# Cross-attention queries contracted in row chunks of 64 and 32, with PSUM laid out anew

**Trace summary.** How to read it: one execution, slowest core, us unless ns; L and a number is a source line. 1 busy time by engine, 2 the same in 40 slices (tenths; PEclk the granted TensorE clock), 3 DMA queues, 4 the chain that set the end, 5 groups by cost and what they waited for, 6 DMA issues and landing times.

```text
span 354.6 us, 14288 instructions
## 1 busy us (share of the span) xinstructions
PE 322.7 (91%) x5988; PEld 273.5 (77%) x5988; DVE 278.3 (78%) x581; ACT 161.5 (46%) x359; POOL 173.9 (49%) x224
## 2 busy tenths in 40 slices
PE   8988998889899986799999999999999999998771
PEld 8777877767777555789888988988898898887550
DVE  1599876777775444889999999989998999997854
ACT  1554353344353665343364356336436534633341
POOL 1354444344425077255556566555655755464532
PEclk9999999999999999989999999999999999999896
DMA  4440633533431115451232133023213302321000
GB/s 129 135 104 10 187 110 108 162 95 113 144 93 33 59 46 118 106 138 39 54 91 61 35 91 92 21 72 91 61 35 91 82 18 71 76 53 27 16 18 30
DMA packets 21809, 27.61 MB, mean 78 GB/s; under 512 B 7473, under 2 KB 17265, under 8 KB 21745
## 3 DMA queue, kind: packets, MB, share of 16 engines
q1 hardware_dynamic: 21312, 26.61, 28.5%
q10 hardware_dynamic: 432, 0.08, 0.1%
HBM read 12.53 MB, written 4.19 MB: 47 GB/s over the span
## 4 chain that ended last, share of the span: by engine, by line
PE 74%; issue 9%; DVE 6%; DMA 5%; POOL 3%; ACT 2%; SPq 0%; POOLq 0%; DVEq 0%; ACTq 0%
PE bank L953 16%; PE bank L1031 16%; PE quad L974 10%; PE bank L775 6%; PE quad L988 4%; PE quad L1004 4%; DMA xall<-x 3%; PE bank L940 3%; PE quad L810 2%; PE bank L791 2%; PE quad L826 2%; PE bank L837 2%; PE bank L767 2%; POOL sd L292 1%; PE quad L875 1%
## 5 line engine op out<-in xcount | busy, mean ns | idle before, releaser
L299 POOL TENSOR_TENSOR pn<-pe,ri 128x512 f32<-128x512 f32 (+1 forms) x32 | 46.4, 1449 | 57.3 <-DVE ri L1186 57.3
L292 POOL TENSOR_TENSOR sd<-sm,mx 128x512 f32<-128x512 f32 (+1 forms) x32 | 46.4, 1450 | 47.5 <-DVE mx L1178 47.5
L1031 PE MATMUL bank<-wvo,ctxo 128*128 128x256 f32 x256 | 62.7, 393 | 1.9 <-ACT ctxo L658 1.6
L1031 PEld LDWEIGHTS bank<-wvo,ctxo 128*128 128x128 f32 x256 | 47.3, 194 | 8.4 <-ACT ctxo L658 2.3
L974 PE MATMUL quad<-kall,qq 64*64 64x64 f32 x2048 | 35.4, 225 | 5.5 <-issue 5.5
L974 PEld LDWEIGHTS quad<-kall,qq 64*64 64x64 f32 x2048 | 33.0, 140 | 7.7 <-issue 6.1
L679 ACT ACTIVATE hsq<-late 128x256 f32<-128x256 f32 x16 | 6.7, 418 | 66.7 <-DVE late L1165 66.7
L775 PE MATMUL bank<-xt,wqkv 128*128 128x128 f32 x256 | 32.8, 281 | 1.5 <-issue 0.9
L953 PE MATMUL bank<-qct,wq_latent 96*128 96x128 f32 x256 | 34.0, 276 | 0.0
L1182 DVE TENSOR_REDUCE rs<-pe 128x16 f32<-128x512 f32 (+2 forms) x33 | 30.2, 915 | 4.1 <-ACT pe L559 3.8
L775 PEld LDWEIGHTS bank<-xt,wqkv 128*128 128x128 f32 x256 | 29.8, 191 | 3.2 <-ACT xt L547 1.0
(11 more groups left out here) (125 smaller groups left out, 613.9 us busy)
## 6 DMA issues: line engine op xcount, KB each, us to landing
q_sw<-q_sin SPq DMA_DIRECT2D x64, 128.0 KB, 2.3
xall<-x SPq DMA_DIRECT2D x16, 128.0 KB
x_dram<-x SPq DMA_DIRECT2D x16, 128.0 KB
qq<-w_o SPq DMA_DIRECT2D x4, 512.0 KB, 5.2
xall<-x_dram SPq DMA_DIRECT2D x16, 128.0 KB, 2.3
out<-res SPq DMA_DIRECT2D x16, 128.0 KB, 2.1
kall<-kall SPq DMA_DIRECT2D x8, 128.0 KB, 2.3
wqkv<-w_qkv_t SPq DMA_DIRECT2D x3, 256.0 KB, 5.4
```

Source lines behind the costliest of these rows:

```text
L292: eng.tensor_tensor(heads_in(sd, p, width, half), heads_in(sm, p, width, half), mx[:, p, some, None].to_broadcast([P, some.stop - some.sta ...
L299: eng.tensor_tensor(heads_in(pn, p, width, half), heads_in(pe, p, width, half), ri[:, p, some, None].to_broadcast([P, some.stop - some.sta ...
L1031: final = eng.matmul(b_y, ctxo[:, p, h, :], wvo[:, h, :], start=h == 0, stop=h == HP - 1)
```

**Old kernel.**

| | before |
|---|---|
| median of 3 runs | 358.84 us (358.6 to 359.12) |
| the profiled execution | 356.51 us, span 354.6 us |
| TensorE matmul busy | 322.7 us (91%) |
| VectorE busy | 278.3 us (78%) |
| ScalarE busy | 161.5 us (46%) |
| GpSimd busy | 173.9 us (49%) |
| granted TensorE clock, mean | 0.981 |

**Reference program.**

```python
q_c = q @ W_dq                                   # 256 -> QC = 96
q_nope = (q_c @ W_uq)                            # 16 heads of 128
q_rope = _rope((q_c @ W_qr), lq)                 # 16 heads of 64, halves swapped and rotated
kv_c = kv @ W_kvc                                # 256 -> 64
k_nope, v, k_rope = kv_c @ W_uk, kv_c @ W_uv, _rope(kv_c @ W_kr, lk)
scores = (q_nope @ k_nope + q_rope @ k_rope) * scale      # masked to a window, softmax
out = (attn @ v) @ W_o
```

**Modification.** The 96 rows of the latent query are split in a chunk of 64 rows and one of 32. Pairs lie in all four banks, two in each; two chunks of 64 rows, for different banks, stand in different row halves of TensorE, and four chunks of 32 rows in its four row quarters. The query weights and `qct` lie in SBUF in matching places, so ScalarE copies each in five pieces, where it was one. Both kinds of queries use the same four banks, so each kind is written when the other has been read whole. All other results move to other banks, and their waits with them; the contexts are copied in two halves in all steps. VectorE multiplies all 8 pairs in one instruction for the sines (first) and one for the cosines; `add_rope` stands ahead of `window_b`, and layernorms of a tile stand one step earlier.

```diff
-            def queries(t, p, kind, groups):
+            def queries(t, p, kind):
                 w = (wq_rope, wq_latent)[kind]
-                eng.wait_ge(b_qc, t + 1)
-                for g in groups:
-                    if kind == 0:
-                        need(eng, b_q_lat, 2 * t + g - 1)
-                    else:
-                        eng.wait_ge(b_q_parts, 2 * t + g + 1)
-                    for h in range(4):
-                        final = eng.matmul(bank[g][:, h * P:(h + 1) * P], w[:, 4 * g + h, :], qct[:, p, :],
-                                          start=True, stop=True)
-                    final.then_inc(b_q_ps, 1)
+                if kind == 0:
+                    eng.wait_ge(b_qc, t + 1)
+                    need(eng, b_q_lat, t)
+                    if t == 0:
+                        eng.wait_ge(kvn_out, 1)
+                        eng.wait_ge(products, 9)
+                else:
+                    eng.wait_ge(b_q_parts, 2 * t + 2)
+                for g in range(2):
+                    for n in (0, 2, 1, 3):
+                        r = rows[n // 2]
+                        eng.matmul(bank[n][:, P * g:P * g + P], w[r, 2 * n + g, :], qct[r, p, 0, :], start=True, stop=False)
+                    for n in range(4):
+                        q = slice(32 * n, 32 * n + 32)
+                        final = eng.matmul(bank[n][:, P * g:P * g + P], w[q, 4 - 4 * (n // 2) + g, :], qct[q, p, 1, :],
+                                          start=False, stop=True)
+                final.then_inc(b_q_ps, 1)
...
             def q_c(t, p):                                  # ScalarE
                 eng.wait_ge(b_qc_ps, t + 1)
-                need(eng, b_q_ps, 4 * (t - 1))
-                eng.activation(qct[:, p, :], b_qcp, ACT.Copy).then_inc(b_qc, 1)
+                need(eng, b_q_ps, 2 * (t - 1))
+                eng.activation(qct[:, p, 0, :], b_qcp(t), ACT.Copy)
+                for n in range(4):
+                    chunk = 64 - 32 * (n // 2)
+                    final = eng.activation(qct[32 * n:32 * n + 32, p, 1, :], b_qcp(t)[chunk:chunk + 32, :], ACT.Copy)
+                final.then_inc(b_qc, 1)
...
             def scores_b(t, p):
-                need(eng, b_c, t - 1)
+                need(eng, c_x2, t - 1)
+                eng.wait_ge(b_qc, upto(t + 2))
+                need(eng, b_c, 2 * (t - 2) + 1)
...
-            def rope_queries(t, p, g):
-                eng.wait_ge(b_q_ps, 4 * t + g + 1)
-                need(eng, b_s_ps, t - 1)
-                need(eng, q_swapped, 64 * t)
-                src = bank[g][:, :].rearrange("p (h q) -> p h q", q=N)
-                for dst, table in ((qq[:, p, 1, 4 * g:4 * g + 4, :], cos_t), (q_sin[:, 4 * g:4 * g + 4, :], sin_q)):
-                    final = eng.tensor_tensor(...)
-                final.then_inc(b_q_parts, 1)
+            def rope_queries(t, p, part):
+                if part == 0:
+                    eng.wait_ge(b_q_ps, 2 * t + 1)
+                    need(eng, q_swapped, 64 * t)
+                    dst, table = q_sin[:, :, :], sin_q
+                else:
+                    need(eng, b_s_ps, t - 1)
+                    dst, table = qq[:, p, 1, :, :], cos_t
+                eng.tensor_tensor(dst.rearrange("p (n h) (b q) -> p n (h b) q", n=4, b=BPT),
+                                  banks[:, :, 0:E].rearrange("p n (h q) -> p n h q", q=N),
+                                  table[:, None, None, :].to_broadcast([P, 4, 4, N]), ALU.mult).then_inc(b_q_parts, 1)
...
             def swap_halves(t):
-                eng.wait_ge(b_q_parts, 2 * t + 2)
+                eng.wait_ge(b_q_parts, 2 * t + 1)
...
             step_b of VectorE
                 if live(i - 2):
                     largest(i - 2, p)
                     quantise(i - 2, p)
+                if live(i + 3):
+                    standardise(i + 3, 1 - p, xall[:, i + 3, :], mv, rstd, xh, b_rstd, b_xt_ps, i + 2, b_xh)
+                if live(i + 1):
+                    add_rope(i + 1, 1 - p)
                 if i == -1:
                     window_b()
-                if live(i + 1):
-                    add_rope(i + 1, 1 - p)
```

More of the change, by code:

```diff
@@ L92, in sem @@
             return ctx.enter_context(nc.semaphore(name))
-        bank = [ctx.enter_context(nc.psum_tensor(f"bank{i}", [P, 512], F32)) for i in range(4)]
+        banks = ctx.enter_context(nc.psum_tensor("banks", [P, 4, 512], F32))
+        bank = [banks[:, i, :] for i in range(4)]
         quad = ctx.enter_context(nc.psum_tensor("quad", [P, 4, 512], F32))
@@ L344, in load_weights @@
                 if i == 2:
-                    for s in range(2):
-                        eng.dma_start(wq_rope[:, :, R * s:R * (s + 1)], w_qr_pairs[s]).then_inc(in_cross_w, 16)
+                    eng.dma_start(wq_rope[0:64, 0:4, :], w_qr_pairs[0:64, 0:4, :]).then_inc(in_cross_w, 16)
+                    eng.dma_start(wq_rope[64:96, 4:8, :], w_qr_pairs[64:96, 4:8, :]).then_inc(in_cross_w, 16)
+                    eng.dma_start(wq_rope[96:P, 4:8, :], w_qr_pairs[0:32, 4:8, :]).then_inc(in_cross_w, 16)
+                    for n in range(4):
+                        place, chunk = 4 - 4 * (n // 2), 64 - 32 * (n // 2)
+                        eng.dma_start(wq_rope[32 * n:32 * n + 32, place:place + 2, :],
+                                      w_qr_pairs[chunk:chunk + 32, 2 * n:2 * n + 2, :]).then_inc(in_cross_w, 16)
                 if i == 3:
                     eng.dma_start(wk[:, :, 0:KVC], w_kvc.rearrange("(k p) c -> p k c", p=P)).then_inc(in_cross_w, 16)
-                    eng.dma_start(wdq[:, :, :], w_dq.rearrange("(k p) c -> p k c", p=P)).then_inc(in_cross_w, 16)
+                    eng.dma_start(wdq[:, :, 0:QC], w_dq.rearrange("(k p) c -> p k c", p=P)).then_inc(in_cross_w, 16)
+                    eng.dma_start(wdq[:, :, QC:P], w_dq[:, 0:P - QC].rearrange("(k p) c -> p k c", p=P)).then_inc(in_cross_w, 16)
                     eng.dma_start(wkvc_t[:, :], w_kvc_t).then_inc(in_cross_w, 16)
@@ L629, in product_out @@
                 elif kind == "queries":
-                    out_t, src = wq_latent[:, 2 * g:2 * g + 2, :].rearrange("q h c -> q (h c)"), src[0:QC, 0:4 * KVC]
+                    for q, rows_from, place in (((0, 64), (0, 64), 2 * g), ((32 * g, 32 * g + 32), (64, 96), 4)) if g < 2 else (
+                            ((64, 96), (64, 96), 2 * g), ((96, P), (0, 32), 2 * g), ((32 * g, 32 * g + 32), (32, 64), 0)):
+                        final = eng.activation(wq_latent[q[0]:q[1], place:place + 2, :].rearrange("q h c -> q (h c)"),
+                                               src[rows_from[0]:rows_from[1], 0:4 * KVC], ACT.Copy)
+                    final.then_inc(products, 1)
+                    return
                 else:
@@ L651, in q_c, with contexts, queries_latent_out @@
                 eng.wait_ge(b_qc_ps, t + 1)
-                need(eng, b_q_ps, 4 * (t - 1))
-                eng.activation(qct[:, p, :], b_qcp, ACT.Copy).then_inc(b_qc, 1)
-            def contexts(t, p):
-                eng.wait_ge(b_c_ps, t + 1)
-                need(eng, b_y_ps, t - 1)
[L658 to L672, removed]
+                need(eng, b_q_ps, 2 * (t - 1))
[4 more added lines that the diff above has]
+                final.then_inc(b_qc, 1)
+            def contexts(t, p, half):
+                eng.wait_ge(b_c_ps, 2 * t + 1 + half)
+                need(eng, b_y_ps, t - 1)
+                src = quad[:, 0:2, 0:E] if half else quad[:, 2:4, 0:E]
+                eng.activation(ctxo[:, p, 4 * half:4 * half + 4, :].rearrange("p (h odd) t -> p odd h t", odd=2),
+                               src.rearrange("p odd (h t) -> p odd h t", h=2), ACT.Copy).then_inc(b_c, 1)
+            def queries_latent_out(t, p):
+                eng.wait_ge(b_q_ps, 2 * t + 2)
                 need(eng, b_s_ps, t - 1)
-                eng.activation(qq[:, p, 0, 4 * g:4 * g + 4, :].rearrange("p h t -> p (h t)"), bank[g][:, :], ACT.Copy).then_inc(b_q_lat, 1)
+                eng.activation(qq[:, p, 0, :, :].rearrange("p (n h) t -> p n (h t)", n=4), banks[:, :, 0:E], ACT.Copy).then_inc(b_q_lat, 1)
             def squares(t, p):
@@ L700, in step_end @@
                     squares(i - 2, p)
-                    contexts(i - 1, 1 - p)
+                    contexts(i - 1, 1 - p, 0)
+                    contexts(i - 1, 1 - p, 1)
                     exps(i, p, N, CROSS_SCALE, end_diff, b_norm, b_exp, 1)
@@ L707, in step_end @@
                     p_t(i - 1, 1 - p, 1)
-                    contexts_of(i - 1, 1 - p, 0)
-                    contexts_of(i - 1, 1 - p, 1)
+                    contexts(i - 1, 1 - p, 0)
+                    contexts(i - 1, 1 - p, 1)
                     squares(i - 2, p)
@@ L721, in step_b @@
                     return
+                if i == -2:
+                    key_rows_out(0)
+                if live(i + 2):
+                    x_t(i + 2, p, b_xt_ps, b_qc_ps, b_xt, b_t)
+                if i == -2:
```

(134 more changed lines are left out.)

75 lines of the change are left out of this document (43 added, 32 removed).

**Forecast.** The prediction took TensorE and VectorE together to set the cross step. From 358.84 us it took 2.5 (steps) and 3.5 (start), added 0.5 (copies) and took 0.5 (tail): about 352.8 us, range 348 to 357.5.

**Effect.** Slower: a run takes 9.1% more time than it did.

The changed kernel takes 387.83 us (386.76 to 390.44, 4 runs) beside 358.72 us for the kernel before (a fourth run added to its three): a ratio of 1.0908, with a 95% interval of 1.0851 to 1.0965. It is slower by 29 us.

What follows compares the result with a forecast made beforehand.

Steps and rivals of the forecast that it cites:

- TensorE saves up to 0.98 us a step: Cross part, both query kinds: eight contractions over 96 rows become six slots, so a step loses at best 0.98 us.
- VectorE sets the step at 12.25 us: Cross steps: two wider products take 2.28 us instead of 2.44; the step falls from 12.41 us, 2.5 us over some 14.
- The five copies cost 0.5 us: Near the turn of the parts: five ScalarE copies instead of one per query product and query chunk add 0.5 us.
- The start gives 3.5 us: Start of the cross part: the addition of swapped halves no longer stands behind the window waiting for ScalarE, saving 3.5 us.
- The tail gives 0.5 us: End of the kernel: contexts copied in halves save 0.5 us.
- The strongest way to slower, 362 us: Scores await residual addition, second queries both products: 0.4 us VectorE stall a step, no start gain; chance of slower 0.13.

**Why the prediction was wrong.**

The main cause: the contraction in chunks of 64 and 32 rows did not shorten TensorE's work, it lengthened it, since each change of chunk width cost about 0.2 us; and its further copies lengthened a chain on ScalarE that TensorE then waited for. With the 96-row contraction and the single copies put back, and all banks left as changed, the kernel took 373.15 us: 14.7 of the 29 us. With the contraction put back but the latent query still copied in five pieces it took 380.74 us; so, taken away in this order, 7.1 us belong to the chunks (with the copies of the query products in pieces, which went with them) and 7.6 us to the copies. The undisturbed step shows the same: 14.11 us as changed, 13.21 without the chunks, 12.77 without the copies too, 12.40 before.

The rest lies in the new layout of PSUM, the memory that TensorE writes. Two orders of work that it had taken away, half of the latent queries behind the weighing and the latent copy ahead of the first exponentials, gave 6.1 us when put back (14.2 us over the kernel before became 8.1, at 364.26 us). What causes the last 8.1 us was not isolated; in the trace 4.5 us of it lie in the steps and 4.75 us in the end.

- **TensorE saves up to 0.98 us a step.** The prediction took this from eight contractions that become six slots, a slot being the chunks that stand side by side. This step failed first. That such a slot costs one contraction was right: six slots of 32-row chunks took 1.55 us where eight full contractions take 1.79. But I took the overlap from the scores, which have one chunk shape throughout, and put the change between shapes at nothing. With 64, 32, 64, 32 rows the eight queries took 2.15 us, with one change less 1.94 us: 0.2 us for every change. Four of them eat more than the two slots saved (2 x 0.22 us). Instead of 0.98 us less, the two kinds of queries took 0.7 us more a step. The Trainium skill, TensorEngine Tiling (Array Packing), section Tiling Modes, says that a change of the tiling mode drains TensorE; the trace agrees in that every change cost, and gives the price, 0.2 us.
- **VectorE sets the step at 12.25 us.** The prediction let its four products become two wider ones, and the step follow. It got them, but stopped setting anything: in 65 us it was busy for 54.79 us, where it had been for 60.84, and stood 1.0 us a step for the rope queries. The step became 14.1 us, by a loop of queries, scores, transposes and weighing on TensorE and then five pieces of work on ScalarE. With the exponentials ahead of the copies on ScalarE, and the feed-forward copy ahead of the latent queries, the step was 13.66 us. The sum for VectorE itself was off too: the four products do not follow one another but stand in two pairs with other work between (at 250.09 and 250.70, then at 252.34 and 252.94 us).
- **The five copies cost 0.5 us.** The four further copies of the latent query cost 7.6 us, measured with the full contraction; the pieces of the query products were not measured alone. I looked at ScalarE's share of busy time (46%) and not at where the copies stand in its list: ahead of the exponentials, the latent queries and the feed-forward copy that TensorE needs to go on. The Trainium skill, TensorEngine Tiling (Array Packing), section Performance Considerations, warns that copying PSUM out may become the bottleneck once packing has made TensorE four times as fast; no run here shows that, since the 7.6 us were measured with the contraction not packed.
- **The start gives 3.5 us.** I followed the first scores, which came 0.65 us earlier. From the first to the second scores 14.60 us passed instead of 8.58: both query kinds now use the same banks, the next tile's queries wait for the latent copy, and that stood behind the first exponentials. TensorE stood 4.11 us for it, and its granted clock then averaged 0.53 for 9 us, where the kernel before had 0.83. With this copy ahead of the exponentials, and half of the latent queries moved behind the weighing, in the kernel with the full contraction, 9.28 us passed instead of 13.21.
- **The tail gives 0.5 us.** It lost 2.6 us (33.6 after the start of the last scores, 31.0 before). In it the transposes waited 4.25 us for VectorE's reading of the feed-forward result in their bank; that this wait is the cause was not shown.
- **The strongest way to slower, 362 us.** The prediction named the residual addition and the undivided second kind of queries, by waits of the scores and of that kind. The side was right, the waits were not: from 180 to 350 us the scores waited 0.3 us in all, and the second kind 0.2 us. What the undivided second kind did was to leave TensorE nothing to do while the contexts were copied, 0.37 us a step; with half of it moved behind the weighing this wait was gone.

**What to carry to other kernels.**

Count how often an engine changes shape, not only how many slots it fills: a packing that saves two slots of 0.22 us and adds four changes of 0.2 us loses. Where copies are added to an engine that is half idle, follow its list in program order to the next thing that the bound engine waits for; on that stretch they cost time that the busy share does not show (here 0.44 us a step of the 1.1 us of four copies). And where two results come to share a bank, look for the work that used to fill the wait between them, in the first step too.

**What the runs showed of the hardware.**

- A change of the chunk's row count on TensorE, and the change from chunks back to full height, cost about 0.2 us each time (2.15, 1.94 and 1.55 us for four, three and one of them, with 12 slot passes of 0.11 us in each). A change from full height into chunks cost some 0.1 us (eight transposes took 1.03 us to the start of the next matmul instead of 0.93).
- Four chunks of 32 x 128 overlap fully within a block: six slots with two passes each took 1.55 us with one change, 0.11 us a pass, the same as the full 96 rows (1.79 us for 16). For chunks of 64 x 128 the same follows as an estimate: a block of two slots took 0.64 us with one change, which leaves 0.11 us for each of four passes.
- A ScalarE copy of 32 x 128 out of PSUM took 0.27 us, as long as one of 128 x 128 (0.28 us): splitting by rows saves nothing there.
- Within the scores, 128 short matmuls in a row, TensorE stood for up to 0.75 us in the run with half as many query instructions again, 0.64 us in one with the full contraction, and 1.53 us there in the last scores. All 30 such stretches of the eight traces, with over 0.15 us from one matmul to the next, ended 1.2 to 1.5 us after a 16 KB packet of the instruction queue had landed.
